# Attention scores of a small vision tower: 32x64 matmuls per head on TensorE's row groups in place of block-diagonal keys

### Which function is being tuned?

```python
def _L0_attn_ref(x, W_qkv, W_proj, b_proj):
    ...
    qkv = qkv.reshape(b, t, HD, 2, H)
    qk = jnp.transpose(qkv[:, :, :, 0, :], (0, 3, 1, 2))
    v = jnp.transpose(qkv[:, :, :, 1, :], (0, 3, 1, 2))
    q = qk
    qsq = jnp.sum(q * q, axis=-1)
    dots = jnp.einsum('bhtd,bhsd->bhts', q, q)
    score = -(qsq[..., :, None] + qsq[..., None, :] - 2.0 * dots)
    ...
    attn = jax.nn.softmax(ALPHA * score * scale, axis=-1)
    out = jnp.einsum('bhts,bhsd->bhtd', attn, v)
    out = jnp.transpose(out, (0, 2, 1, 3)).reshape(b, t, dim)
    return out @ W_proj + b_proj
...
h = h + _L0_attn_ref(_layernorm(h, axis=-1), ...)
h = h + _L0_ffn_ref(_layernorm(h, axis=-1), ...)
```

### Which lines change?

`rdiag` and its mask are gone. Both halves of the transposed b are copied as they are (`bT`), one copy each. A score matmul takes one head of one sequence: 32 rows of aT and bT, 64 columns each way, 64 matmuls per group. They go in two halves p (row groups 2p and 2p+1), and the scores of a row group and of all four tiles share one PSUM bank. The exponentials are still four of 128x512 per group, one per row group. The heads, 32 matmuls per group, write 17 columns for each sequence and head, and the head outputs of a half lie densely in a bank of their own half: one reciprocal and one product evict them. The order of work in the loop changes with it on TensorE, ScalarE and VectorE.

```diff
+        bT = arena_a[:, 0:2 * 2 * GTOK].rearrange("p (u f t) -> p u f t", u=2, f=2)
+        probs = arena_a[:, 2 * 2 * GTOK:2 * 2 * GTOK + 4 * GTOK].rearrange("p (r t f j) -> p r t f j", r=4, t=GT, f=2)
...
+            def e_exp(g, r):
+
+                act.wait_ge(S["scores_ready"], 2 * g + r // 2 + 1)
+                if g >= 1:
+                    act.wait_ge(S["heads_in_psum"], 2 * (g - 1) + r // 2 + 1)
+                act.activation(probs[:, r].rearrange("p t f j -> p (t f j)"), banks[3 + r][:, :], ACT.Exp)\
+                   .then_inc(S["probs_ready"], 1)
...
-            def e_r1(g):
+            def e_bT(g):
...
-                for k in range(GT):
-                    r = slice(HP * k, HP * k + HP)
-                    act.activation(rdiag[r, g % 2, 1, :, k, :],
-                                   banks[1][r, :].rearrange("p (s t) -> p s t", s=GSEQ), ACT.Copy)\
-                       .then_inc(S["rdiag1_done"], 1)
+                act.activation(bT[:, g % 2, 1], banks[1][:, :], ACT.Copy).then_inc(S["bT_high_copied"], 1)
...
                 e_exp(g, 0)
+                e_exp(g, 1)
...
                     if old:
                         e_oT(g - 1)
+                    e_exp(g, 2)
+                    e_exp(g, 3)
                     if nxt:
                         e_qv(g + 1)
-                    e_exp(g, 1)
                 if nxt:
                     e_a(g + 1)
-                e_exp(g, 2)
-                if nxt:
                     e_aT(g + 1)
-                e_exp(g, 3)
-                if nxt:
-                    e_r1(g + 1)
+                    e_bT(g + 1)
...
-            def d_r0(g):
+            def d_bT(g):
...
-                dve.tensor_tensor(
-                    rdiag[:, g % 2, 0],
-                    banks[0][:, :].rearrange("p (s t) -> p s t", s=GSEQ).unsqueeze(2)
-                    .to_broadcast([P, GSEQ, GT, L]),
-                    head_mask[:, :].unsqueeze(1).unsqueeze(3).to_broadcast([P, GSEQ, GT, L]), ALU.mult)\
-                   .then_inc(S["rdiag0_done"], 1)
+                dve.tensor_copy(bT[:, g % 2, 0], banks[0][:, :]).then_inc(S["bT_low_copied"], 1)
+
+            def d_o(g, p):
+
+                dve.wait_ge(S["heads_in_psum"], 2 * g + p + 1)
+                src = banks[3 + 2 * p][:, 0:2 * HEADS * VW].rearrange("p (x v) -> p x v", v=VW)
+                dve.reciprocal(rden[:, p], src[:, :, HD]).then_inc(S["sums_inverted"], 1)
+                dve.wait_ge(S["sums_inverted"], 2 * g + p + 1)
                 if g >= 2:
                     dve.wait_ge(S["oT_in_psum"], g - 1)
...
+                dve.tensor_tensor(o_sb.rearrange("p u t b (f q) d -> p u (t b f) q d", f=2)[:, g % 2, :, p, :],
+                                  src[:, :, 0:HD],
+                                  rden[:, p].unsqueeze(2).to_broadcast([P, 2 * HEADS, HD]), ALU.mult)\
+                   .then_inc(S["heads_done"], 1)
...
                 d_o(g, 0)
                 if old:
                     d_ln2(g - 1)
+                d_o(g, 1)
                 if nxt:
                     d_c(g + 1)
                 if old:
                     d_ln2_apply(g - 1)
-                d_o(g, 1)
                 if nxt:
-                    d_r0(g + 1)
-                d_o(g, 2)
-                d_o(g, 3)
+                    d_bT(g + 1)
...
+            def t_s(g, p):
...
+                if g >= 1:
+                    pe.wait_ge(S["heads_done"], 2 * (g - 1) + p + 1)
+                    pe.wait_ge(S["probs_ready"], 4 * (g - 1) + 2 * p + 2)
+                for t in range(GT):
+                    for f in range(2):
+                        for r in (2 * p, 2 * p + 1):
+                            for b in range(2):
+                                rows, ts = slice(HP * r, HP * r + HP), slice(P * t + L * b, P * t + L * b + L)
+                                c = P * t + L * f
+                                mm = pe.matmul(banks[3 + r][L * b:L * b + L, c:c + L], aT[rows, g % 2, f, ts],
+                                               bT[rows, g % 2, f, ts], start=True, stop=True)
                 mm.then_inc(S["scores_ready"], 1)
...
+            def t_o(g, p):
+
+                pe.wait_ge(S["probs_ready"], 4 * g + 2 * p + 2)
+                if p == 0:
                     pe.wait_ge(S["v_copied"], GT * (g + 1))
...
+                o_ps = banks[3 + 2 * p][:, 0:2 * HEADS * VW].rearrange("p (t b f v) -> p t b f v", t=GT, b=2, f=2)
+                for t in range(GT):
+                    for f in range(2):
+                        for k in range(2):
+                            v = VW * (4 * f + 2 * p + k)
+                            mm = pe.matmul(o_ps[L * k:L * k + L, t, :, f, :], probs[:, 2 * p + k, t, f, :],
+                                           vbd[:, g % 2, t, :, v:v + VW], start=True, stop=True)
                 mm.then_inc(S["heads_in_psum"], 1)
...
+                    t_s(g, 1)
                     if old:
                         t_ot(g - 1)
                     if nxt:
                         t_qv(g + 1)
-                    t_s(g, 1)
                 t_o(g, 0)
                 if old:
                     t_y(g - 1)
                 if nxt:
                     t_a2(g + 1)
-                t_s(g, 2)
+                t_o(g, 1)
                 if nxt:
                     t_at(g + 1)
-                t_o(g, 1)
-                t_s(g, 3)
-                if nxt:
                     t_bt(g + 1)
-                t_o(g, 2)
                 if old:
                     t_x2(g - 1)
-                t_o(g, 3)
-                if old:
                     t_l(g - 1)
```

More of the change, by code:

```diff
@@ L74, in vit_tower_kernel @@
         ones_bf = sb("ones_bf", [P, P], BF16)
-        head_mask = sb("head_mask", [P, GT])
         iota_e = sb("iota_e", [P, E])
@@ L116, in vit_tower_kernel @@
         xT = arena_a[:, :].rearrange("p (f t) -> p f t", f=2)
-        RW = GSEQ * GT * L
-        rdiag = arena_a[:, :].rearrange("p (u f s h t) -> p u f s h t", u=2, f=2, s=GSEQ, h=GT)
-        assert XS == 2 * 2 * RW
+        bT = arena_a[:, 0:2 * 2 * GTOK].rearrange("p (u f t) -> p u f t", u=2, f=2)
+        probs = arena_a[:, 2 * 2 * GTOK:2 * 2 * GTOK + 4 * GTOK].rearrange("p (r t f j) -> p r t f j", r=4, t=GT, f=2)
         arena_b = sb("arena_b", [P, 10 * 1024 + 512])
@@ L147, in vit_tower_kernel @@
         xnT = part(2 * GTOK).rearrange("p (u t) -> p u t", u=2)
-        probs = part(2 * 512).rearrange("p (u t) -> p u t", u=2)
         sq = part(GTOK)
         aT = part(2 * 2 * GTOK).rearrange("p (u f t) -> p u f t", u=2, f=2)
-        assert o >= experts_low
+        o = max(o, experts_low)
         o_sb = part(2 * GTOK).rearrange("p (u t b j d) -> p u t b j d", u=2, t=GT, b=2, j=4)
@@ L164, in vit_tower_kernel @@
         c8 = sb("c8", [P, 2, 3, GT * HEADS])
-        rden = sb("rden", [P, 2, 16])
+        rden = sb("rden", [P, 2, 2 * HEADS])
         stats = sb("stats", [P, GT, 6])
@@ L191, in vit_tower_kernel @@
                  "xT_copied qv_in_psum q_copied q_squared v_copied q_norms q_rows_done seq_norm_ps "
-                 "root_first scale_steps b_rows_done aT_in_psum aT_copied bT_in_psum rdiag0_done "
-                 "rdiag1_done scores_ready probs_ready heads_in_psum sums_inverted heads_done oT_in_psum "
+                 "root_first scale_steps b_rows_done aT_in_psum aT_copied bT_in_psum bT_low_copied "
+                 "bT_high_copied scores_ready probs_ready heads_in_psum sums_inverted heads_done oT_in_psum "
                  "oT_copied proj_in_psum h_added ln2_stat ln2_mv ln2_eps ln2_rstd ln2_xn x2T_in_psum "
@@ L239, in load_chunk @@
                 if n == 0:
-                    sp.wait_ge(S["heads_in_psum"], TILES)
+                    sp.wait_ge(S["heads_in_psum"], 2 * GROUPS)
                 if n >= XR:
@@ L324, in _ @@
                     ln1_rstd(n - 3)
[L325 to L329, removed]
             def scatter(b, t, k):
@@ L429, in e_qv @@
                 if g == 0:
-                    act.wait_ge(S["s_prep"], 20)
+                    act.wait_ge(S["s_prep"], 15)
                     act.wait_ge(S["s_bg"], 5)
@@ L442, in e_qv @@
                     if g >= 2:
-                        act.wait_ge(S["heads_in_psum"], GT * (g - 1))
+                        act.wait_ge(S["heads_in_psum"], 2 * (g - 1))
                     for b in range(2):
@@ L471, in e_aT @@
                     if g >= 2:
-                        act.wait_ge(S["scores_ready"], GT * (g - 1))
+                        act.wait_ge(S["scores_ready"], 2 * (g - 1))
                     act.activation(aT[:, g % 2, f], banks[1 + f][:, :], ACT.Copy).then_inc(S["aT_copied"], 1)
-            def e_r1(g):
+            def e_bT(g):
                 act.wait_ge(S["bT_in_psum"], 2 * g + 2)
-                if g == 0:
-                    act.wait_ge(S["s_bg"], 7)
                 if g >= 2:
-                    act.wait_ge(S["scores_ready"], GT * (g - 1))
-                for k in range(GT):
-                    r = slice(HP * k, HP * k + HP)
```

(54 more changed lines are left out.)

### What did one profiled run look like?

The page is one execution under the profiler, slowest core; times in us unless marked ns, Lnnn a source line. Parts: engine busy times, 40 slices in busy tenths (PEclk is TensorE's granted clock), DMA queues, the critical chain, the costliest instruction groups (busy, mean ns, idle before and its releaser), DMA issues.

```text
span 426.5 us, 6924 instructions
## 1 busy us (share of the span) xinstructions
PE 280.4 (66%) x1918; PEld 216.7 (51%) x1918; DVE 265.6 (62%) x923; ACT 170.3 (40%) x331; POOL 184.8 (43%) x213
## 2 busy tenths in 40 slices
PE   1887655339989898998559748258999969700000
PEld 0343424326767676777347537247898868700000
DVE  5668999954598989889899535683232234432221
ACT  1265431335756556565125111026665746500000
POOL 5146443600040422200006777707760177777772
PEclk9999985658999999999787885659999989965555
DMA  6999700000000000000001111177969667752321
GB/s 206 380 412 404 274 1 2 0 0 2 0 2 2 0 2 2 0 2 2 0 0 38 56 45 55 44 200 207 271 201 270 189 194 204 182 146 74 80 74 50
DMA packets 51299, 45.55 MB, mean 107 GB/s; under 512 B 4288, under 2 KB 42816, under 8 KB 51008
## 3 DMA queue, kind: packets, MB, share of 16 engines
q1 hardware_dynamic: 30272, 28.34, 20.1%
q0 software_dynamic: 4096, 8.40, 7.0%
q10 hardware_dynamic: 16896, 8.39, 6.7%
HBM read 22.04 MB, written 23.07 MB: 106 GB/s over the span
## 4 chain that ended last, share of the span: by engine, by line
DVE 36%; PE 30%; POOL 12%; issue 10%; DMA 5%; ACT 3%; DVEq 1%; POOLq 0%; ACTq 0%
POOL arena_a L340 7%; PE bank L1247 6%; PE bank L1266 5%; POOL xg_rows L334 5%; PE bank L1129 3%; DMA y_rows<-arena_b 3%; DVE arena_a L796 3%; PE bank L1043 3%; PE bank L1089 2%; PE bank L1004 2%; DMA arena_a<-y_rows,pos_u 2%; PE bank L1103 2%; PE bank L1233 2%; DVE arena_b L816 2%; DVE xn L843 2%
## 5 line engine op out<-in xcount | busy, mean ns | idle before, releaser
L334 POOL DMA_INDIRECT xg_rows<-xn,pos_u x64 | 62.0, 969 | 56.1 <-DVE pos_u L916 37.6
L340 POOL DMA_INDIRECT arena_a<-y_rows,pos_u x64 | 61.0, 953 | 39.4 <-DMA y_rows<-arena_b 20.2
L960 DVE COPY arena_b<-keys_sb 128x128 f32 x128 | 22.0, 252 | 52.3 <-issue 46.9
L358 POOL TENSOR_TENSOR rstd<-veps,mhalf 128x4 f32<-128x4 f32 x8 | 8.2, 1026 | 95.1 <-DVE veps L836 95.0
L1247 PE MATMUL bank<-arena_b 128*128 128x128 f32 x256 | 37.4, 291 | 9.0 <-issue 4.0
L1247 PEld LDWEIGHTS bank<-arena_b 128*128 128x128 f32 x256 | 32.3, 198 | 15.0 <-issue 13.8
L1089 PE MATMUL bank<-arena_a,arena_b 128*64 128x256 f32 x256 | 38.0, 421 | 0.0
L1103 PE MATMUL bank<-arena_b 128*128 128x128 f32 x256 | 36.4, 287 | 0.9 <-DVE arena_b L816 0.9
L968 DVE SCALAR_TENSOR_TENSOR h<-arena_a,topw,h 128x128 f32<-128x128 f32 x32 | 11.3, 352 | 39.0 <-DMA arena_a<-y_rows,pos_u 39.0
L1103 PEld LDWEIGHTS bank<-arena_b 128*128 128x128 f32 x256 | 32.5, 199 | 5.6 <-issue 5.6
L1266 PE MATMUL bank<-values_sb,arena_b 128*128 x256 | 34.8, 280 | 0.4 <-issue 0.4
(11 more groups left out here) (159 smaller groups left out, 574.8 us busy)
## 6 DMA issues: line engine op xcount, KB each, us to landing
xg_rows<-zeros SPq DMA_DIRECT2D x32, 256.0 KB, 5.6
arena_b<-xg_rows SPq DMA_DIRECT2D x32, 256.0 KB, 3.5
y_rows<-arena_b ACTq DMA_DIRECT2D x32, 256.0 KB
arena_a<-patches_t SPq DMA_DIRECT2D x8, 512.0 KB, 8.4
keys_sb<-keys_t SPq DMA_DIRECT2D x1, 2048.0 KB, 13.3
values_sb<-values_t SPq DMA_DIRECT2D x1, 2048.0 KB, 17.6
tokens_out<-arena_a SPq DMA_DIRECT2D x8, 256.0 KB, 2.4
xg_rows<-xn,pos_u POOLq DMA_INDIRECT x64, 2.2
```

Source lines behind the costliest of these rows:

```text
L334: pool.indirect_dma_start(xg_dram[b], bass.IndirectOffsetOnAxis(ap=pos_u[:, k, t:t + 1], axis=0), xn[:, t, :], None).then_inc(S[f"scat{b}" ...
L340: pool.indirect_dma_start(yg[:, t % YR, k, :], None, y_dram[int(t >= BT[0])], bass.IndirectOffsetOnAxis(ap=pos_u[:, k, t:t + 1], axis=0))\
L960: dve.tensor_copy(keyc[:, n % 2, t:t + 1, :], keys_sb[:, bass.ds(e, 1), :]).then_inc(S["keys_copied"], 1)
```

### What were the times without the change?

| | |
|---|---|
| time, median of 3 runs | 434.46 us (427.54 to 434.53) |
| span of the profiled execution | 426.5 us |
| PE busy in the span | 280.4 us (66%), 1918 matmul records |
| VectorE (DVE) busy | 265.6 us (62%) |
| ScalarE (ACT) busy | 170.3 us (40%) |
| 150.00 to 168.80 us, in the loop | PE 16.88 us busy, DVE 16.59, ACT 11.09, granted clock 1.00 |
| L810 reciprocals of row sums, eight per group | mean 204 ns |
| L484 copies of the upper heads' b, four per group | mean 588 ns |

### What did the forecast say?

A chain passed between TensorE and VectorE was taken to bound the attention loop: per group 18.4 - 5.3 + 7.9 = 21.0 us, 2.6 more, over 5 to 6 groups about +14 us, so 448 us, range 428 to 466.

### Did it help?

The edit cost 1.9% of the run time.

| | before | after |
|---|---|---|
| time, median | 434.50 us (4 runs, 427.54 to 435.93) | 439.26 us (4 runs, 437.56 to 448.28) |
| span of the profiled execution | 426.5 us | 435.8 us |
| PE busy, matmul records | 280.4 us, 1918 | 270.5 us, 2942 |
| DVE busy | 265.6 us | 230.5 us |
| ACT busy | 170.3 us | 155.2 us |

The ratio of the times after to before is 1.0189, 95% interval 1.0115 to 1.0263: slower, by 1.2 to 2.6%. Runs of one and the same kernel fall into a faster and a slower group and lie up to 11 us apart (the profiled execution before, 426.5 us, is one of the faster), so ratios here are taken from the faster runs alone and need not be those of the medians. Inside the attention loop I therefore compare group times in the traces, and the start of the instruction that ends the routing of the first block, which is 222.54 us before and 229.56 us after.

What follows compares the result with a forecast made beforehand.

Steps and rivals of the forecast that it cites:

- the terms for the small matmuls: TensorE's chain per group: the whole scores at 5.1 us and half the heads at 1.9 us come onto it.
- 40 ns a score record: TensorE's scores, 128 records per group: 60 ns each, lowered to 40 for four tiles side by side, so 5.1 us.
- The strongest case that I had set against my forecast: Attention loop: small matmuls overlap fourfold, near 20 ns a record, VectorE's 4 us leave the chain: 422 us; faster by over 2%, 0.18.
- score and head tiles that leave the chain: TensorE's chain per group: two score tiles and three head tiles go, 5.3 us.
- half of the heads: TensorE's chain per group: half the heads come onto it, 1.9 us of the 3.8 counted for all.
- longer wait: Ahead of VectorE's scale steps: the second half's heads are evicted first, about 0.9 us more per group.
- The new order takes work away from TensorE's wait: Attention loop: all scores come first, so what TensorE did while it waited for VectorE is taken away.
- VectorE's relief is largely off the chain: Attention loop: VectorE saves some 4 us per group, but the product already ran beside head tiles, little on the chain.
- the routing iteration and what follows it add little: End of the loop: the routing group hides most behind VectorE, scatters may absorb the last; 5 to 6 groups count.
- That VectorE's longer chain alone costs: Attention loop, rival from the experiments: VectorE's longer chain by itself, without the clock, causes the loss; no chance given.
- That 32x64 matmuls cannot hold the clock: TensorE, rival from the experiments: the small matmuls load the array lightly and pull the clock down; no chance given.

### Why was the prediction right, and which of its steps were not?

**The main cause.** The change makes TensorE's attention work so light that TensorE no longer keeps its clock: in the loop the granted clock falls from 1.00 to about 0.8, and a group of 512 tokens takes 20.6 us instead of 18.6. With useless matmuls put into TensorE's wait ahead of the transposes of the next group's b rows, and nothing else altered, the clock stayed at 1.00 and a group took 17.9 us: 2.7 us of the 20.6 are what the lost clock costs. The kernel took 427.2 us with them, 439.3 without (0.9915 and 1.0189 of the kernel before). With VectorE's eviction of the second half of the heads also put back behind the scale steps, and one more useless matmul ahead of the logits, a group took 16.9 us, in one run. At the full clock the change is a gain inside the loop; that the whole kernel gains on the kernel before is not shown by the filling alone (interval 0.9820 to 1.0009).

**Direction and size.** I forecast slower, 448 us in 428 to 466; it was slower, 439.26 us, ratio 1.0189, at the edge between "within 2%" and "slower by over 2%", to which I had given 0.22 and 0.60. Per group I had 21.0 us, it is 20.6; for the kernel I had 14 us more, the medians differ by 4.8 and the profiled spans by 9.3. The agreement is partly luck: the terms for the small matmuls were 4.0 us too large, and the clock, 2.7 us, was missing.

**The step that failed: 40 ns a score record.** I took the 60 ns of the 64x64 output projection and granted four tiles side by side a third off. On the chain, 125 of the group's 128 records took 1.93 us at the full clock, 15 ns each; 1.9 us for the scores of a group, not 5.1. The strongest case that I had set against my forecast counted on 20 ns a record and a gain; its premise held and the gain did not come, because of the clock. A record here moves 64 columns where that of the output projection moves 128, and four tiles share the array where there two do; halving 60 twice gives 15, but no run tries either alone, and the same scaling fails for the heads: 34 columns on two tiles would give 16 ns, and 32 records took 1.06 us, 33 ns each. The Trainium skill, "TensorE: Matmul & The Clock Gate", Part 3 (packing small matmuls), says that small matmuls at different tile positions of the array run concurrently; the 15 ns against 60 are in line with that.

**The term that was missing: the clock.** At the full clock the sum would have been 18.6 (a group before, on the mean) - 5.3 (score and head tiles that leave the chain) + 1.9 (scores) + 1.1 (half of the heads, where I had 1.9) + 1.2 (longer wait, where I had 0.9) = 17.5 us; with the clock held it measured 17.9. The groups of the changed kernel measured 18.7 and 22.6 us in turn, because the clock was low for the transposes of b and of x2 (the rows after the second normalization) in each, and in every second one on through logits, scores and projection. I had read 1.00 in the windows before and took it for given, while the change was about to empty them: TensorE's work between the end of the output projection and the b transposes shrank, and its wait there grew from 1.0 to 4.08 us. I had treated that wait as a matter of its length alone. The same page of the Trainium skill, section "Loop structure matters more than you think", has a loop with its matmuls back to back as the good case, and one with a long wait for a DMA ahead of every matmul, whose matmuls run cold, as the bad one. The trace agrees, with VectorE as what is waited for: after 4.1 us of waiting the b transposes took 1.97 us instead of 1.09, and in the kernel before, with 3.5 us added to VectorE's chain, it was the same.

**What was right.** The new order takes work away from TensorE's wait, and VectorE's relief is largely off the chain: its busy time in the span fell by 35 us (265.6 to 230.5) and the time did not. The eviction of the second half of the heads ahead of VectorE's scale steps (small operations that lead to the next group's b) was put at 0.9 us and cost 1.2: 0.7 for the eviction, and the rest because some of the scale steps now meet GpSimd's additions. Also right was that the routing iteration and what follows it add little: the routing ends 7.0 us later in the trace after, and the span is 9.3 us longer.

**The rivals.** That VectorE's longer chain alone costs: with the chain shortened by 1.2 us the groups took 21.4 us and the fourth ended when it had before the shortening, since the clock fell in all of them. That 32x64 matmuls cannot hold the clock: with the wait filled they ran at 1.00 in all groups of the trace. Standing still is not the whole story either. With VectorE's order put back and the wait cut to 2.85 us, the b transposes came at full speed in four of five groups and the clock fell only after them. With that wait filled as well, and no wait above 0.7 us left, the scores still ran wholly or partly at half speed in most groups of the one trace, that of the slowest of ten runs. One more matmul between the x2 transposes and the logits went with full clock throughout, in one run. So the clock can be lost behind the long wait too, somewhere between the b transposes and the scores. What in the light pieces of that stretch lets it go, and how often, these runs do not separate.

### What carries over to other kernels?

When a change makes TensorE's part lighter, ask what its clock was before and what will fill the time that comes free: 2.7 us per group were lost to the clock here, more than the 0.7 us by which the group at the full clock was shorter than before. Look for the same instructions with two durations in one trace; scores of 1.93 and of 3.28 us in neighbouring groups pointed to the clock before any run. And do not price small tiles by the time of the nearest instruction: here 60 ns stood for records that took 15 and 33.

### What did the runs show of the hardware that I had not expected?

- Useless matmuls made the kernel faster: four of them in a wait, 3.4 us a group, took 2.7 us off it (20.6 to 17.9), because the transposes, the scores and the projections kept the full clock.
- Some small VectorE steps double while GpSimd adds. In the kernel after, two rows of the timeline, GpSimd's additions and a scale step that fell among them, with 128x32 elements:

```profile
139.41 3.81 POOL L315 TENSOR_TENSOR h<-h,bias_b 128x128 f32<-128x128 f32 x8
139.47 0.44 DVE L748 TENSOR_TENSOR c<-c 128x32 f32<-128x32 f32 x1
```

  With the eviction moved behind the scale steps the same step was over before the additions began:

```profile
137.19 0.19 DVE L748 TENSOR_TENSOR c<-c 128x32 f32<-128x32 f32 x1
...
137.75 3.83 POOL L315 TENSOR_TENSOR h<-h,bias_b 128x128 f32<-128x128 f32 x8
```

  0.44 us became 0.19. In the group before the routing of the kernel after, at 203 us, where no additions ran, the same step took 0.19 us as well. Not every step doubles: the reciprocal of the same size took 0.35 us in both places. Delaying the chain by 0.7 us cost 0.5 us more, because it slid under another engine's work.
- What the loop gains does not all reach the end. With the wait filled to size the routing ended 14.8 us earlier than in the changed kernel and the profiled span was 9.4 us shorter (435.8 to 426.4). Where the rest went stays open.
